# Moving the first two groups' operands within SBUF, and re-placing projections and GpSimd work in a transformer block

## What was changed

- Groups 0 and 1 of batch 0 get their q and k rows by 48 DMAs from the part tiles straight to `qs` and `ks`, issued by SyncE (26), ScalarE (18) and GpSimd (4). Batch 0's stores to DRAM come after SyncE's moves; only groups 2 and 3 of batch 0 are loaded from there.
- Batch 1's transposes and projections, which stood ahead of the loop, stand among the leading maxima with those of batches 2 and 3.
- The first normalisation of batches 1 to 3 goes from VectorE to GpSimd.
- GpSimd's splits, gates and biases get other places in the groups; a group's maxima are turned at unit 3, not 2.

```diff
@@ -72,6 +72,7 @@
     LDG = 16 * 4
     LDM = 16 * 2
     BANKS = 3
+    DIRECT = 2
 
     BLOCKS = (2 * TOK - NX) // P + NX
     REGION = TOK // P + 1
@@ -248,6 +249,8 @@
         part3 = [sem(f"part3_{n}") for n in "qk"]
         scr_w = [sem(f"scr_w_{n}") for n in "qk"]
         v_r = sem("v_r"); lg_r = sem("lg_r"); px_r = sem("px_r"); tabz = sem("tabz")
+        first_sp = [sem(f"first_sp{G}") for G in range(DIRECT)]
+        first_act = [sem(f"first_act{G}") for G in range(DIRECT)]; first_pool = sem("first_pool")
         ld = [sem(f"ld{r}") for r in range(RING)]
         ldm = [sem(f"ldm{r}") for r in range(RING)]
         mx_ready = sem("mx_ready"); mx_used = sem("mx_used"); mneg_r = sem("mneg_r")
@@ -273,15 +276,16 @@
 
 
 
-        AHEAD = {(G, s): (kind, c) for G, c in ((-2, 2), (-1, 3))
-                 for s, kind in ((0, "xnT"), (3, "q"), (4, "k"), (5, "v"))}
+        AHEAD = {(-2, 2): ("xnT", 1), (-2, 4): ("q", 1), (-2, 5): ("k", 1), (-2, 6): ("v", 1),
+                 (-2, 7): ("xnT", 2), (-1, 0): ("q", 2), (-1, 1): ("k", 2), (-1, 2): ("v", 2),
+                 (-1, 4): ("xnT", 3), (-1, 5): ("q", 3), (-1, 6): ("k", 3), (-1, 7): ("v", 3)}
         BEHIND = {(0, 6): "aT", (0, 7): "y", (1, 7): "h2T", (2, 0): "lg", (2, 2): "px"}
 
         def extras(G, s):
 
             b, g = G // GB, G % GB
             todo = []
-            if s == 2 and 0 <= G + 1 < GROUPS:
+            if s == 3 and 0 <= G + 1 < GROUPS:
                 todo.append(("m", G + 1))
             if s == 4 and G >= 1:
                 todo.append(("o", G - 1))
@@ -293,7 +297,7 @@
 
 
         LAST = {0: "aT", 1: "y", 5: "h2T", 6: "lg", 7: "px"}
-        ring = [("xnT", 0)] + [(kind, 1) for kind in ("xnT", "q", "k", "v")]
+        ring = [("xnT", 0)]
         for G in range(-2, GROUPS):
             for s in range(UNITS):
                 if G >= 0:
@@ -314,6 +318,15 @@
         def tiles(kind, n):
 
             return bank(kind, n)[:].rearrange("p (t e) -> p t e", e=P)
+
+
+        def move_part(engine, done, n, G, slots):
+
+            to, part = (qs, ks)[n][G], (Q_PART, K_PART)[n]
+            for slot in slots:
+                for a in range(2):
+                    row, at = HALF * a + S * slot, 2 * S * PAIRS * G + S * PAIRS * a
+                    engine.dma_start(to[row:row + S], parts[n][at:at + S * PAIRS, part[slot], :]).then_inc(done, 16)
 
         block = ctx.enter_context(nc.Block())
 
@@ -390,12 +403,20 @@
                     sp.dma_start(slots_scr[bass.ds(values[e], P), :], pads[:]).then_inc(pad_w, 16)
 
             for i, ready in enumerate((part1, part2, part3)):
-                for n in range(2):
-                    sp.wait_ge(ready[n], 1)
+                sp.wait_ge(ready[0], 1)
+                move_part(sp, first_sp[0], 0, 0, [slot for slot in range(SLOTS_P) if Q_PART[slot] == i])
+            sp.wait_ge(part3[1], 1)
+            sp.wait_ge(pads_r[0], 2)
+            move_part(sp, first_sp[0], 1, 0, (2,))
+            move_part(sp, first_sp[1], 0, 1, range(SLOTS_P))
+            for n in range(2):
+                for i in range(PARTS):
                     store_part(n, 0, i)
-            for G in range(RING):
+            for G in range(DIRECT, RING):
                 sp.wait_ge(pads_r[G], 2)
                 load(G)
+                if G == DIRECT:
+                    load_max(0)
             for G in range(-1, GROUPS):
                 b, g = G // GB, G % GB
                 if 1 <= G and G + 3 < GROUPS:
@@ -403,7 +424,7 @@
                 if g == 2 and b >= 1:
                     sp.wait_ge(h2_r, b)
                     sp.dma_start(h2c[:, 1, :, 0:E], h2).then_inc(h2b_r, 16)
-                if G + 1 < GROUPS:
+                if 0 < G + 1 < GROUPS:
                     load_max(G + 1)
                 if g == 3 and (G + 5) // GB < B:
                     store_parts(0, (G + 5) // GB)
@@ -505,6 +526,14 @@
 
                 pool.wait_ge(qk_r[n], c)
                 pool.wait_ge(scr_w[n], 16 * SLOTS_P * c)
+                if c == 1:
+                    for G in range(DIRECT):
+                        if n == 0 or G == 0:
+                            pool.wait_ge(first_sp[G], 16 * 2 * (SLOTS_P + (G == 0)))
+                        if n == 1:
+                            pool.wait_ge(first_act[G], 16 * 2 * (SLOTS_P - 3 * (G == 0)))
+                    if n == 1:
+                        pool.wait_ge(first_pool, 16 * 2 * 2)
                 for i in range(PARTS):
                     if i < PARTS - 1:
                         link(pool.tensor_copy(parts[n][:, i, :], rest[n][c]))
@@ -595,27 +624,51 @@
                 pool.indirect_dma_start(y_scr, bass.IndirectOffsetOnAxis(ap=dest[:, i:i + 1], axis=0), yb[i % XR][:],
                                         None, bounds_check=2 * TOK - 1, oob_is_err=False).then_inc(y_w[i % XR], 16)
 
+            pool.wait_ge(part1[1], 1)
+            pool.wait_ge(pads_r[0], 2)
+            move_part(pool, first_pool, 1, 0, (0, 3))
+
+            def norm1(c):
+
+                bc = (P, TT, E)
+                rows = slice(c * TT, (c + 1) * TT)
+                link(pool.tensor_tensor(rstd1[:, rows], vareps1[:, rows], mhalf[:, rows], ALU.pow))
+                link(pool.tensor_tensor(xn[c], x_all[:, rows, :], mv1[:, rows, 0:1].broadcast_to(bc), ALU.subtract))
+                pool.tensor_tensor(xn[c], xn[c], rstd1[:, rows].rearrange("p (t o) -> p t o", o=1).broadcast_to(bc),
+                                   ALU.mult).then_inc(xn_r, 1)
+
             pool.wait_ge(stat_r, 1)
-            link(pool.tensor_tensor(rstd1[:, TT:NT], vareps1[:, TT:NT], mhalf[:, TT:NT], ALU.pow))
-            pool.sem_inc(rstd0_r, 1)
-            for n in range(2):
-                split(n, 1)
+            norm1(1)
+            norm1(2)
             for G in range(-2, GROUPS):
                 b, g = G // GB, G % GB
                 if 0 <= G + 1 < GROUPS:
                     max_split(G + 1)
                     v_group(G + 1)
                 if G == -1:
+                    norm1(3)
+                    split(0, 1)
+                if G == 0:
+                    split(1, 1)
                     pool.wait_ge(row_r, 4)
                     gate(ga_row)
                 if G == 1:
+                    gate_wo()
+                    bias_x(0)
+                if G == 2:
                     gate(gb_row)
-                if G == 2:
                     shift_cb()
-                    gate_wo()
-                if G in (2, 3):
-                    for d in range(2 * (G - 2), 2 * (G - 1)):
-                        bias_x(d)
+                if G == 3:
+                    split(0, 2)
+                    bias_x(1)
+                if G == 4:
+                    split(1, 2)
+                    split(0, 3)
+                if G == 7:
+                    bias_x(2)
+                if G == 8:
+                    split(1, 3)
+                    bias_x(3)
                 if g == 1 and b >= 1:
                     norm2(b - 1)
                 if g == 2 and b >= 1:
@@ -625,8 +678,6 @@
                 if g == 3 and b >= 1:
                     for k in range(TT, 2 * TT):
                         enter(b - 1, k)
-                if g in (2, 3) and b >= 0 and b + 2 < B:
-                    split(g - 2, b + 2)
 
             pool.wait_ge(stat2_r, B)
             pool.tensor_tensor(rstd[:], vareps[:], mhalf[:, 0:TT], ALU.pow).then_inc(rstd_r, 1)
@@ -703,10 +754,19 @@
                 first_part(n, mxp[n][:, 0, :])
             for n in range(2):
                 second_part(n)
+            act.wait_ge(part1[1], 1)
+            act.wait_ge(pads_r[0], 2)
+            move_part(act, first_act[0], 1, 0, (5,))
+            act.wait_ge(part2[1], 1)
+            move_part(act, first_act[0], 1, 0, (1, 4))
             v_copy(0, mxp[0][:, 1, :])
             act.wait_ge(row_ps, 1)
             for n, src in enumerate((mxp[1][:, 1, :], ring_ps[1][:], ring_ps[2][:], pv[:])):
                 act.copy(mod_row[:, n].rearrange("p b e -> p (b e)"), src).then_inc(row_r, 1)
+
+            act.wait_ge(part3[1], 1)
+            act.wait_ge(pads_r[1], 2)
+            move_part(act, first_act[1], 1, 1, range(SLOTS_P))
 
             take_act = {"xnT": modulate, "q": lambda c: qk_copy(0, c), "k": lambda c: qk_copy(1, c),
                         "v": lambda c: v_copy(c, bank("v", c)[:]), "m": m_rows, "aT": a_copy, "h2T": h2_copy}
@@ -719,8 +779,6 @@
                     act.wait_ge(pv_done, 2 * TT * (G - 1) + 2 * (kt + 1))
                 act.activation(probs[:, kt, j, :], bank("sc", NS * G + n)[:], ACT.Exp, scale=EXP_SCALE).then_inc(p_ready, 1)
 
-            for kind in ("xnT", "q", "k", "v"):
-                take_act[kind](1)
             for G in range(-2, GROUPS):
                 b, g = G // GB, G % GB
                 for s in range(UNITS):
@@ -967,9 +1025,6 @@
                 dve.wait_ge(x_in[c], 16)
             stats_1(1, B - 1).then_inc(stat_r, 1)
             make_pads()
-            dve.wait_ge(rstd0_r, 2)
```

(14 more changed lines are left out.)

## The computation

```
mod = (silu(c) @ wmod).reshape(4, 6, 1, -1)
sa, ca, ga, sb, cb, gb = (mod[:, n] for n in range(6))
ga = (2 * (ga >= 0) - 1) * maximum(abs(ga), 0.25)      # gb likewise
h = layernorm(x) * (1 + ca) + sa
q, k = h @ Wq, h @ Wk; v = k                            # 16 heads of 8
x = x + ga * (softmax(q k^T * 128**-0.5) v @ Wo + bo)
h = layernorm(x) * (1 + cb) + sb
logits = h @ router_w.T                                 # top 2 of 8, softmax over the two
x = x + gb * sum(weight * (w2 @ gelu(w1 h + b1) + b2))
```

## Baseline

| | before |
|---|---|
| median of 3 runs | 356.11 us (355.9 to 360.1) |
| the profiled execution | 355.33 us, its span 353.5 us |
| granted TensorE clock, mean | 0.933 |
| TensorE busy | 287.7 us (81%) |
| VectorE busy | 247.9 us (70%) |
| ScalarE busy | 230.0 us (65%) |
| GpSimd busy | 173.3 us (49%) |
| chain that ended last | PE 52%, DVE 19%, POOL 7%, issue 7%, ACT 7%, DMA 4% |

### Its profile

The page is one execution under the profiler, slowest core; times in us unless marked ns, Lnnn a source line. Parts: engine busy times, 40 slices in busy tenths (PEclk is TensorE's granted clock), DMA queues, the critical chain, the costliest instruction groups (busy, mean ns, idle before and its releaser), DMA issues.

```text
span 353.5 us, 7649 instructions
## 1 busy us (share of the span) xinstructions
PE 287.7 (81%) x2507; PEld 153.9 (44%) x2507; DVE 247.9 (70%) x553; ACT 230.0 (65%) x522; POOL 173.3 (49%) x268
## 2 busy tenths in 40 slices
PE   2828779996999996999999999988978699899600
PEld 1614222221232321232322323337968689899500
DVE  5664988996899995889899896416758335445226
ACT  1433258996787875878789878966676638677500
POOL 6127650778706377606355064711627765454512
PEclk9988988999899996999999999999999969999955
DMA  6245023111421221443244211620214222121085
GB/s 194 76 137 151 3 91 98 49 49 46 135 80 59 76 66 45 137 145 113 77 134 138 63 61 32 219 69 9 62 32 114 78 76 64 53 67 52 18 210 146
DMA packets 34278, 31.15 MB, mean 88 GB/s; under 512 B 5167, under 2 KB 27827, under 8 KB 34240
## 3 DMA queue, kind: packets, MB, share of 16 engines
q1 hardware_dynamic: 31968, 26.43, 25.9%
q0 software_dynamic: 2272, 4.24, 3.4%
HBM read 17.50 MB, written 12.62 MB: 85 GB/s over the span
## 4 chain that ended last, share of the span: by engine, by line
PE 52%; DVE 19%; POOL 7%; issue 7%; ACT 7%; DMA 4%; DVEq 1%; SPq 1%; POOLq 0%; ACTq 0%
PE pv L1164 13%; PE ring L1148 7%; PE mxp L1282 7%; DVE mcol L852 7%; PE mxp L1292 7%; PE mxp L1137 5%; ACT probs L720 4%; PE ring L1105 3%; PE ring L1178 2%; DMA probs<-y_scr 2%; POOL slots_scr L588 1%; POOL w_all L511 1%; ACT o_sb L682 1%; PE ring L1193 1%; DVEq L1010 1%
## 5 line engine op out<-in xcount | busy, mean ns | idle before, releaser
L852 DVE TENSOR_REDUCE mcol<-mxp 128x2 f32<-128x1024 f32 x128 | 149.1, 1220 | 18.1 <-PE mxp L1137 17.2
L720 ACT ACTIVATE probs<-ring 128x512 f32<-128x512 f32 x256 | 139.0, 595 | 28.8 <-PE ring L1148 26.6
L1164 PE MATMUL pv<-probs,vcur 128*32 128x256 f32 x1024 | 83.6, 400 | 1.8 <-ACT o_sb L682 1.8
L1148 PE MATMUL ring<-qs,ks 51*128 51x512 bf16 x256 | 79.9, 392 | 2.1 <-DVE attn L861 0.9
L1137 PE MATMUL mxp<-ks,qs 48*128 48x512 bf16 x256 | 72.9, 394 | 8.3 <-DVE mcol L852 8.0
L595 POOL DMA_INDIRECT y_scr<-yb,dest x39 | 39.2, 1005 | 36.2 <-ACT yb L753 24.1
L745 ACT ACTIVATE g_sb<-mxp,w_blk 128x128 f32<-128x128 f32 x156 | 44.4, 368 | 6.9 <-PE mxp L1282 5.6
L1282 PE MATMUL mxp<-xbT,w_blk 128*128 128x128 f32 x312 | 43.2, 283 | 5.3 <-DVE xbT L996 3.1
L1292 PE MATMUL mxp<-w_all,g_sb 128*128 x312 | 43.2, 284 | 2.3 <-ACT g_sb L745 2.3
L1164 PEld LDWEIGHTS pv<-probs,vcur 128*32 128x32 f32 x1024 | 20.8, 109 | 53.6 <-issue 42.3
L1282 PEld LDWEIGHTS mxp<-xbT,w_blk 128*128 128x128 f32 x312 | 38.8, 195 | 7.2 <-DVE xbT L996 6.5
(11 more groups left out here) (187 smaller groups left out, 316.1 us busy)
## 6 DMA issues: line engine op xcount, KB each, us to landing
q_scr<-parts_q SPq DMA_DIRECT2D x24, 128.0 KB
k_scr<-parts_k SPq DMA_DIRECT2D x24, 128.0 KB
ks<-k_scr SPq DMA_DIRECT2D x32, 96.0 KB, 2.2
qs<-q_scr SPq DMA_DIRECT2D x32, 96.0 KB, 2.3
xb<-slots_scr SPq DMA_DIRECT2D x39, 65.0 KB, 1.8
w_all<-in_w1b SPq DMA_DIRECT2D x8, 258.0 KB
w_all<-in_w2T SPq DMA_DIRECT2D x8, 256.0 KB
probs<-y_scr SPq DMA_DIRECT2D x4, 512.0 KB, 6.2
```

Source lines behind the costliest of these rows:

```text
L720: act.activation(probs[:, kt, j, :], bank("sc", NS * G + n)[:], ACT.Exp, scale=EXP_SCALE).then_inc(p_ready, 1)
L852: dve.tensor_reduce(mcol[G % 2][:, :, u], mxp[u % 2][:], AX_X, ALU.max, negate=True).then_inc(mx_used, 1)
L1148: pe.matmul(bank("sc", NS * G + n)[:], ks[g][rows, pr, P * kt:P * (kt + 1)], qs[g][rows, pr, :], start=True, stop=True).then_inc(sc_ready, 1)
L1164: last = pe.matmul(pv[32 * j:32 * (j + 1), cols], vcur[G % 2][:, kt, j, :], probs[:, kt, j, cols], start=kt == 0 and c == 0, stop=kt == TT ...
```

## A guess before measuring

Two waits were taken to bound the kernel: the way to group 0's leading maxima, and GpSimd inside the groups. Gains of 4.5 + 3 + 3.9 + 1 - 1, near 11.5 us, gave 344.5 us, range 338 to 351.5.

## On the chip

Change in run time: -2.8%.

The changed kernel took 347.83 us (median of 4 runs, 343.9 to 349.38), the kernel before beside it 358.11 us (355.9 to 360.27). The ratio is 0.9724 with a 95% interval of 0.9672 to 0.9776 (disturbed runs are left out of it): 2.8% faster, by that ratio 9.9 us, interval 8.0 to 11.7; the medians themselves lie 10.3 us apart. The profiled execution took 346.67 us with a span of 344.8 us, against 353.5 us.

The account below looks back on a forecast made before the run.

Parts of the forecast that it names:

- the mechanism in the groups: Groups near 80 and 130 us: GpSimd's work holds up TensorE; a maxima interval with a split lasts 17.3 us, against 13.4.
- the gain at the start: Before the first score: direct moves let maxima begin earlier, so the scores start 4.5 us earlier after some is given back.
- the gain from GpSimd: In the groups: spreading GpSimd's work gives back about 3 us near 80 us, 3.9 near 130, perhaps 1 after it.
- a crowded group 0: Group 0: a key split and a gate make about 13 us of GpSimd work for a 10 us group, 1 us lost.
- the strongest way to the other side: Start and groups 0 to 4: late moves and normalisation, GpSimd behind, stalls only change places; about 358 us, no own chance.
- earlier maxima: Start: group 0's moves landed near 21 us, TensorE free at about 21.5, so the first maximum comes 9.5 us earlier.
- projections and a late modulation: Leading maxima: three batches' projections instead of two, and ScalarE's twelve moves delaying batch 1's modulation, give back 5 us.

## Review

### Why the prediction was right, and where it was not

The forecast was 344.5 us with a range of 338 to 351.5; 347.83 us was measured, by the ratio 9.9 us below the kernel before beside it, where 11.5 us had been forecast. The direction and the main size came out, and so did the mechanism in the groups; the gain at the start did not. Of the terms, the gain from GpSimd was sized too small, the gain at the start too large, and one cost was not in the sum.

**The main cause.** GpSimd's work in the groups was bunched. In two groups its split of queries ran so late (behind gates and biases in the first, behind the entry of routed rows in the second) that the maxima of the next group were split after TensorE needed them: two waits, 3.08 and 2.69 us, with TensorE, VectorE and ScalarE all nearly idle. Spreading that work, and nothing else, took the kernel before from 356.85 to 347.58 us (ratio 0.9709, 0.9622 to 0.9796). Two intervals between groups shrank, 14.22 to 9.95 us and 14.92 to 9.95 us, 9.25 us together, and the other thirteen stayed. The other way round, the changed kernel with GpSimd's old order put back took 354.56 us, and TensorE waited four times for the split maxima, 4.2 us in all.

**The stalls** were forecast at 3 us near 80 us, 3.9 near 130 and 1 after it, less 1 us for a crowded group 0: 6.9 us. The mechanism held. The second place brought 4.97 us against 4.9 forecast, the first 4.27 against 3, since only idle time had been counted there. After each wait TensorE ran 4 to 5 us at a granted clock of 0.63 or 0.50 instead of 1.00, so that 5.8 us of waiting cost 9.25 us. The 1 us lost in group 0 came out at about half where it came at all: where TensorE got through group 0 at full clock, the next interval was 0.54 to 0.60 us longer than usual (with the rows of the maxima issued first, and with GpSimd's old order put back in the changed kernel); in the changed kernel's profile, with a slower group 0, it was not. The outcome named as the strongest way to the other side, a GpSimd that falls behind through groups 0 to 4, did not come: in the changed kernel TensorE never waited for split maxima.

**The start** was forecast to bring the scores forward by 4.5 us: 9.5 us for earlier maxima, less about 5 us given back by projections and a late modulation. This step failed in its first number. One direct move took 0.74 us of SyncE's queue to issue (12 in 8.88 us) where 0.44 us, read from the loads, had been assumed, so the last moves for group 0 ended their issue at 22.9 us instead of 19. ScalarE was through with its five copies at 22.9 us instead of 21.5. The first maxima began 5.9 us earlier, not 9.5. TensorE stood idle for 6.62 us before them and got 0.50 of its clock from 24.6 to 31 us; the query projection of batch 1, begun in that stretch, took 2.08 us and that of batch 2, at full clock, 1.10 us. ScalarE's twelve further moves took 8.7 us of its queue where 5 to 6 had been estimated, and it modulated batch 1 only at 29.31 us (24.76 in the kernel before). Behind the leading units (the maxima computed ahead of the first score) came one more projection of values (1.16 us), and then 1.25 us of waiting for the rows of the maxima, which SyncE issued behind 26 moves, 12 stores, a wait of 4.3 us for these to land, and a load. All of the lead was given back: the first score stood at 48.98 us against 48.92. With only those rows issued earlier it stood at 47.88 us. Two more profiles of each start, which differ from these two only in later work, show no clear lead either: 52.40 and 49.17 us with the old one, 50.08 and 50.12 with the new one.

What the new start (direct moves, moved projections and normalisation) is worth in the total can't be told from nothing. With turning at unit 3 the kernel took 349.36 us without the new start and 347.83 with it, with turning at unit 2 347.58 and 347.05, and these pairs did not run side by side; by the ratios to the kernel before beside each run, the start gains 3.1 us in the first pair (0.9812 and 0.9724) and loses 1.1 us in the second (0.9709 and 0.9741). With the direct moves alone undone the kernel took 350.08 us, but of the 3.5 us between the two profiles only 1.1 us lay where the moves act. The moved normalisation and the moved projections were not run by themselves.

**What was not in the sum:** turning a group's maxima (their transpose on TensorE) at unit 3 instead of 2. It costs 0.12 to 0.17 us in most groups, 1.7 us in all (sum of the intervals 163.04 without, 164.75 us with it), since the turn no longer fills a wait for ScalarE's copy.

That the time fell inside the range is in part luck. The 4.5 us at the start did not come and 1.7 us of cost had been overlooked, while the groups gave 9.25 us where 6.9 had been forecast; the errors partly cancel. In the two profiles the start gave 0.3 us, the groups 7.2 us (9.25, less the turning and 0.3 us in one late interval) and the end 1.2 us, 8.7 us together; the runs give 9.9 us, 8.0 to 11.7.

The Trainium skill, "DMA: Bandwidth & Descriptors", section "Issuing engines are not separate DMA queues", says that issuing from several engines saves only the initiating sequencer's time, which it calls usually small relative to the DMA. With moves of 16 KB it is not small here: 26 moves held SyncE's queue from 12.55 to 31.82 us, 0.74 us each, while the four moves issued by GpSimd landed 1.9 us (median) after their issue.

### What to carry to other kernels

Price a helper engine's bunched work by the waits of the busiest engine behind it, and add the slow-clock stretch after each wait, if the profile shows one: two waits of 5.8 us together cost 9.25 us here. Compare kernels by intervals between markers that recur once per group: outside the two stalls they agreed within 0.02 us between executions whose starts differed by 4 us, and so found a cost of 0.17 us a group. Look at the granted clock of each interval before comparing it. Many small DMAs from one queue cost their issue time one after another, and whatever small and urgent transfer stands behind them waits: put it ahead.

### What the runs showed of the hardware that was not expected

A direct move of 16 KB within SBUF took 0.74 us of SyncE's queue to issue (12 in 8.88 us), a load of 96 KB from DRAM 0.41 to 0.45 us (2 in 0.81 or 0.89 us). The runs don't show why.

In three executions of kernels that share the old start (one turns the maxima a unit later) the first copy came between 64.12 and 68.30 us. The granted clocks from 49 to 64 us were 0.89 (64.12), 0.77 (65.93) and 0.69 (68.30). Meanwhile ordinary group intervals, all at 1.00, repeated to 0.02 us. Late in the groups one interval took 9.4 us in some executions and 10.8 in others, with 0.50 to 0.52 of the clock for 3 us of it in the latter, though in one of the latter (new start, turning at unit 2) TensorE's longest marked wait between 205 and 214 us was 0.64 us. The scatter between these profiles sits in the start, in that interval and in the stretch after the last copy (115.9 to 118.9 us).
